# A vision tower on one core: 34 constant TensorE products taken out between the first attention scores

### What does this kernel compute?

```python
h = _L0_tok_ref(x, L0_tok_W, L0_tok_gamma)          # (4, 256, 256)
h = h + _L0_attn_ref(_layernorm(h, axis=-1), ...)
h = h + _L0_ffn_ref(_layernorm(h, axis=-1), ...)
...
scores = jnp.einsum('bhqd,bhkd->bhqk', q, k) * scale
attn = jax.nn.softmax(scores, axis=-1)
msa = jnp.einsum('bhqk,bhkd->bhqd', attn, v)
...
top_p, top_e = jax.lax.top_k(jax.nn.softmax(x2 @ router_w, axis=-1), 2)
h = h + jnp.where(m, jax.nn.gelu(xd @ w_in[e] + b_in[e]), 0.0)
y = y + jnp.where(m, h @ w_out[e] + b_out[e], 0.0)
```

### What was edited?

All calls of `spin` that stand behind `scores(0, 0)` are taken out, 34 products in all. The 78 products ahead of it stay, and every other unit of every engine keeps its place.

```diff
@@ -1529,33 +1529,20 @@
             qk_product(1, 1)
             spin(2)
             scores(0, 0)
-            spin(2)
             scores(0, 1)
-            spin(2)
             scores(0, 2)
             scores(0, 3)
-            spin(2)
-            spin(2)
             scores(0, 4)
-            spin(2)
-            spin(6)
             for h in range(5, 8):
                 scores(0, h)
-            spin(6)
             scores(0, 8)
             scores(0, 9)
-            spin(2)
             v_product(1)
-            spin(2)
             max_transposes(0, 0)
             for h in range(10, 13):
                 scores(0, h)
-            spin(2)
-            spin(2)
             scores(0, 13)
             scores(0, 14)
-            spin(2)
-            spin(2)
             scores(0, 15)
             scores_t(0, 0)
             scores_t(0, 1)
```

### What did one profiled run look like?

The page is one execution under the profiler, slowest core; times in us unless marked ns, Lnnn a source line. Parts: engine busy times, 40 slices in busy tenths (PEclk is TensorE's granted clock), DMA queues, the critical chain, the costliest instruction groups (busy, mean ns, idle before and its releaser), DMA issues.

```text
span 226.7 us, 4765 instructions
## 1 busy us (share of the span) xinstructions
PE 211.7 (93%) x1776; PEld 177.5 (78%) x1776; DVE 147.9 (65%) x398; ACT 138.2 (61%) x270; POOL 104.0 (46%) x98
## 2 busy tenths in 40 slices
PE   7996869899899999999999999999999999899994
PEld 5875746554576789999998677988995589799994
DVE  1289957987758775978888653489774035754335
ACT  2115583197658877436658969836669795386451
POOL 8522272049921087899088200640350946305450
PEclk9999997999999999999999999999999999999999
DMA  6995977100000023400000005500010000001001
GB/s 183 366 422 237 231 197 204 51 2 5 1 2 3 0 72 99 112 4 0 0 3 4 3 10 165 155 1 3 0 48 7 0 3 0 0 3 46 0 4 46
DMA packets 10098, 15.26 MB, mean 67 GB/s; under 512 B 1060, under 2 KB 8620, under 8 KB 9820
## 3 DMA queue, kind: packets, MB, share of 16 engines
q1 hardware_dynamic: 8712, 13.28, 18.7%
q10 hardware_dynamic: 1364, 1.68, 2.7%
HBM read 7.52 MB, written 1.05 MB: 38 GB/s over the span
## 4 chain that ended last, share of the span: by engine, by line
PE 77%; DVE 10%; ACT 4%; issue 4%; DMA 2%; SPq 1%; POOL 1%; ACTq 0%; DVEq 0%; POOLq 0%
PE bank L1267 28%; PE bank L1498 12%; PE bank L1389 7%; PE bank L1504 6%; PE bank L1373 5%; PE bank L1341 5%; PE bank L1511 4%; PE bank L1284 3%; DVE neg_max L933 3%; ACT probs L625 3%; DMA k_st<-piece 2%; PE bank L1402 2%; DVE stats L829 1%; PE bank L1427 1%; PE bank L1409 1%
## 5 line engine op out<-in xcount | busy, mean ns | idle before, releaser
L433 POOL TENSOR_TENSOR g_lo<-stage_o,g_hi 128x512 fp32r<-128x512 f32 x31 | 40.4, 1306 | 61.5 <-ACT g_hi L671 59.4
L933 DVE TENSOR_REDUCE neg_max<-bank 128x2 f32<-128x512 f32 x64 | 41.6, 685 | 9.5 <-PE bank L1341 9.2
L625 ACT ACTIVATE probs<-bank 128x512 f32<-128x512 f32 x64 | 35.2, 593 | 8.9 <-PE bank L1373 8.6
L963 DVE SCALAR_TENSOR_TENSOR stage_o<-bank,gate,stage_o 128x256 f32<-128x256 f32 x50 | 21.8, 478 | 24.1 <-PE bank L1504 23.7
L1267 PE MATMUL bank<-x2T_hi,wi_hi 128*128 128x256 f32 x128 | 37.3, 292 | 0.0
L1267 PE MATMUL bank<-x2T_hi,wi_lo 128*128 128x256 f32 x128 | 36.0, 282 | 0.0
L1267 PE MATMUL bank<-x2T_lo,wi_hi 128*128 128x256 f32 x128 | 35.9, 280 | 0.0
L665 ACT ACTIVATE stage_o<-bank,cols 128x256 f32<-128x256 f32 x64 | 26.7, 471 | 12.9 <-PE bank L1267 12.7
L671 ACT ACTIVATE g_hi<-stage_o 128x512 fp32r<-128x512 f32 x32 | 20.2, 632 | 17.0 <-PE bank L1504 16.2
L1341 PE MATMUL bank<-k_st,q_st 96*128 96x256 bf16 x128 | 24.1, 281 | 3.5 <-DMA k_st<-piece 1.5
L1498 PE MATMUL bank<-wo_hi,g_hi 128*128 128x256 f32 x128 | 26.9, 291 | 0.2 <-ACT stage_o L681 0.2
(11 more groups left out here) (134 smaller groups left out, 419.1 us busy)
## 6 DMA issues: line engine op xcount, KB each, us to landing
q_st<-piece SPq DMA_DIRECT2D x24, 128.0 KB, 2.5
k_st<-piece SPq DMA_DIRECT2D x18, 128.0 KB, 2.6
wo_raw<-w_out_dram SPq DMA_DIRECT2D x1, 2048.0 KB, 13.0
wi_raw<-w_in_dram SPq DMA_DIRECT2D x1, 2048.0 KB, 17.2
xs<-xT_dram SPq DMA_DIRECT2D x4, 336.0 KB, 4.4
k_st<-piece ACTq DMA_DIRECT2D x6, 128.0 KB, 3.5
out_dram<-stage_o SPq DMA_DIRECT2D x3, 256.0 KB, 2.2
wa_raw<-w_attn_dram SPq DMA_DIRECT2D x1, 520.0 KB, 8.8
```

Source lines behind the costliest of these rows:

```text
L433: pool.tensor_tensor(g_lo[e % 2][:], g[e % 2][:], g_hi[e % 2][:].bitcast(F32), ALU.subtract).then_inc(s_glo, 1)
L625: act.activation(probs[:, h % (2 * G), :, :], both(ps_t[h % 2]), ACT.Exp, scale=SCALE).then_inc(s_exp, 1)
L933: dve.tensor_reduce(neg_max[:, :, h], both(ps_s[h % 2]), AX, ALU.max, negate=True).then_inc(s_max, 1)
L963: ins = dve.scalar_tensor_tensor(out=a[:, tt, :], in0=half(ps_expert(b, e), tt), scalar=gate[b % 2][:, tt, e:e + 1], in1=a[:, tt, :], op0= ...
```

### How fast was the old version?

| | before |
|---|---|
| median of 3 runs | 228.71 us (227.64 to 228.97) |
| the profiled execution | 228.2 us, span 226.7 us |
| TensorE products busy | 211.7 us, 93% of the span |
| VectorE, ScalarE, GpSimd busy | 147.9, 138.2, 104.0 us |
| mean granted TensorE clock | 0.992 of full speed |
| share of the chain that ended last | TensorE 77%, VectorE 10%, ScalarE 4% |
| products of `spin`, before the edit | 112, 18.3 us busy on the page |

### What did the forecast say?

VectorE was taken to pace the kernel from first score to first transposed score, TensorE from about 44.5 us on. The terms -1.3 + 0.5 + 0.4 + 1.8 gave +1.4 us, 230.1 us, range 227.6 to 232.4 us.

### Did it help?

Slower: a run takes 1.4% more time than it did.

| | before | after |
|---|---|---|
| median | 228.37 us (4 runs, 227.64 to 228.97) | 231.47 us (4 runs, 231.36 to 231.85) |
| ratio | | 1.0144, 95% interval 1.0115 to 1.0173 |
| profiled execution, its span | 228.2 us, 226.7 us | 231.36 us, 229.8 us |
| mean granted TensorE clock | 0.992 | 0.955 |

A forecast was written before the change was run, and what follows sets the result against it.

The forecast's parts named there:

- The first term: Between first score and first transposed score: VectorE's 1.28 us idle behind the run of eight half-clock products goes, -1.3 us.
- The second term: Value product, before the dense stretch: 2.8 instead of 1.41 us at half clock, mostly hidden by VectorE's work, +0.5 us.
- The third term: Six more heads at half clock: each score 0.2 us longer, partly hidden, +0.4 us.
- The fourth term: Behind 44.5 us: the clock needs about 3.4 us to come back and TensorE loses roughly half of it, +1.8 us.
- The prediction's way to the other side: The value product's twelve products raise the clock, the scores behind hold it; only the 1.3 us gain remains, 227.4 us.

### Why was the prediction right in direction and too small?

The main cause of the 3.1 us is TensorE's clock. With the 34 products out, the clock was granted at half speed from 32.5 to 53.0 us, in place of 33.2 to 36.6 us. From the first transposed score to the second group of value products, the dense stretch, TensorE paces the kernel, and there the same instructions took 9.57 us in place of 6.77 us: +2.80 us of the +3.1 us of span. With all 34 products kept but cut from 256 to 32 columns, so that order, number and weight loads of the instructions were those of before, the kernel still took 1.4% more (ratio 1.0139, 1.0069 to 1.021, four executions). So it is the work in the array that the products were worth, not their places in the queue.

The prediction was 230.1 us, 1.4 us above the 228.7 us of before, and 231.47 us were measured, 3.1 us above 228.37 us. The direction was right, and for the reason given, a clock still at half when the dense stretch begins. The size was not: the change was more than twice the forecast one, and the outcome, slower by over 1%, had been given 0.34, against 0.60 for within 1%. The prediction added four terms, -1.3, +0.5, +0.4 and +1.8 us. The profiled executions show -1.0, +1.2, +0.3 and +2.8 us in their places, and a first score that came 0.2 us sooner for no reason in the edit.

The first term was the idle time of VectorE behind a run of eight constant products, expected to go. It did go: the eighth row maximum ended 1.0 us sooner behind the first score than before. But the gain was gone again by 41.5 us, where VectorE began the eleventh maximum in both kernels (41.53 and 41.54 us).

The second term was the value product at half clock, expected at 2.8 us and at a cost of 0.5 us, most of it hidden behind VectorE's own work. It took 2.56 us in place of 1.41 us, and cost more than predicted: from the end of the eighth maximum to the start of the eleventh went 4.12 us in place of 2.94 us, +1.2 us. VectorE, now running early, met the value product and waited 1.27 us. I had let VectorE's own work hide most of it, and that work had moved forward with the maxima.

The third term was six more heads with slower scores, +0.4 us. From the eleventh maximum at 41.5 us to the first transposed score after took 3.15 us and before 2.84 us, +0.3 us.

The fourth term was the clock's return in the dense stretch, expected about 3.4 us behind 44.5 us, at a cost of 1.8 us (half of 3.4 us is 1.7 us). This is the step that was mis-sized most. The clock stayed at half to 53.0 us, 8.3 us behind the first transposed score, and the cost was 2.80 us. I took the length from before, where the half speed had been left after 3.4 us; but the stretch there was filled with the very products that the change takes out. In the kernel with only the late products out, a first low with constant products in it lasted 3.4 us (33.6 to 37.0 us), and a second without them 6.8 us (43.9 to 50.7 us). The share lost was also not the half of my reckoning: 2.80 us over 8.3 us is 0.34 us per microsecond. On the chain of before, ScalarE has 1.09 us and VectorE 0.70 us of the dense stretch, which a slower TensorE does not lengthen; on the chain of after there is only TensorE.

The prediction's way to the other side, a clock that the value product raises and the scores hold, was open in part. With only the 18 late products out the clock was back at 37 us and still fell again near 43.9 us, in the profiled execution; two of its ten executions had only 3.6 and 0.5 us at half clock in all (mean clocks 0.992 and 0.999) and took 227.83 and 227.84 us. With all 34 out, no execution of four was under 231.36 us.

The half clock over the whole of the 20.5 us did not cost half of it. From 32.5 to 44.7 us VectorE set most of the pace; behind the eighth maximum, at 37.4 us, that part lost 1.5 us (the second and third term), and the dense stretch 2.8 us. The Trainium skill, "TensorE: Matmul & The Clock Gate", section "HAM oscillation — how this bites in real kernels", prices a throttled time at that time x (1 - 1.2/2.4), half of it. For the 20.5 us of after that is, by this page of the Trainium skill, an estimate of 10.2 us, and 3.1 us were measured. The measurement decides; the rule bounds the loss from above here.

What stays open is why the clock came back as late as it did. In after TensorE's products were busy for all of the 8.3 us from 44.7 us, and the clock rose only at the end of them; before, it rose after 3.4 us, with constant products in between. No run here changed one property of the scores alone.

### What carries over to other kernels?

Work on TensorE whose result nobody reads, ahead of a stretch that TensorE paces, can be worth more than the time it takes: here the clock with which that stretch began hung on it (full with the 34 products, half without). Price a change of TensorE's load by two questions: at which clock does the next dense stretch begin, and who paces while the clock is low; here 12 us at half clock with VectorE pacing most of the time took back a gain of 1.0 us and another 0.5 us, and in the dense stretch 8.3 us cost 2.8 us. And look at the granted clock of every execution, not of one: the same program took 227.8 us and 231.1 us here, with 0.5 and 11 us at half clock.

### What did the runs show of the hardware that was not expected?

- The clock fell here without a gap of 1.5 us ahead of it. With 14 constant products filling the wait ahead of the first score down to 0.68 us the clock still fell, at 37.1 us in place of 32.5 us; from 33.0 to 37.5 us the products were busy for 0.43 to 1.09 us of each 1.50 us, and the longest single wait was 0.99 us.
- The clock of one and the same kernel differs between executions. The kernel before had 3 executions of 19 at a mean clock of 1.000 (226.72, 226.76 and 227.67 us), one at 0.999, and 15 at 0.992 or 0.993. The kernel with only the late products out went from 0.976 to 0.999, with 3.3 us between its fastest and slowest. The Trainium skill, "TensorE: Matmul & The Clock Gate", section "What's actually happening", tells of one kernel that had 6, 11 or 14 products at the low clock in different executions; the spread here, 0.5 to 11 us at half clock in ten executions, agrees with that in kind.
- The time at half clock alone does not give the time of an execution. With all 34 products out, an execution at a mean clock of 0.968 (14.7 us at half) took 231.46 us, and two at 0.955 (20.7 us) took 231.36 and 231.47 us. With only the early products out, eight executions at 0.985 took 227.93 to 230.47 us. Two things are seen to differ in the profiled executions, the start of the first score (30.93 to 32.20 us) and the place of the low clock; how much of this spread is due to which is not shown.
- A busy TensorE is no sign of a full clock: after shows it busy for 3.70 of 3.70 us with 18 products, where before had 37 in 3.42 us.
